# A patch-attention and delta-rule network on eight cores: projecting keys and queries by dimension, another order for the last pair, one weight table, another scratch layout

## What was changed

1. Keys and queries come out by dimension: the weights (64 columns of them) are stationary and the patches move, so the result needs no turning. The two patches of a pair stand in the two halves of the partitions, three groups of 64 dimensions side by side. Scores, maximum and exponential of pair t are done in step t, in a bank that alternates. Values keep the old form, with 192 columns.
2. The last pair is loaded as patches, query weights, key weights, value weights, and worked in that order; its softmax is done ahead of the tail.
3. Eleven transfers of small weights become one table.
4. The scratch of the inverse is laid out by token: the store scatters 64-byte pieces, the load reads whole rows.

```diff
-            def kv_chunk(t, k):
-                for e in range(2):
-                    last = mm(PS[64 * e:64 * e + 64, 0, 0:2 * ATT], xt[t % 2][:, k, 64 * e:64 * e + 64],
-                              w_kv[t % 2][:, e, :, k, :], k == 0, k == CH - 1)
...
-            def own_queries(t, k):
...
-            def turn_qk(a):
...
+            def pair_bank(t):
+                return 1 + t % 2
+            def keys(t, *groups):
+                if groups[0] == 0:
+                    pe.wait_ge(S[f"kv_in{t % 2}"], (t // 2 + 1) * 16)
+                    need(pe, "exp_ready", 2 * (t - 1))
+                for g in groups:
+                    for k in range(CH):
+                        for e in range(2):
+                            last = mm(PS[HD * e:HD * e + HD, pair_bank(t), HD * g:HD * g + HD], w_kv[t % 2][:, e, 0, k, HD * g:HD * g + HD],
+                                      xt[t % 2][:, k, 64 * e:64 * e + 64], k == 0, k == CH - 1)
+                return last
+            def queries(t):
...
+                            last = mm(PS[HD * e:HD * e + HD, pair_bank(t), at:at + T32], w_q[t % 2][:, e, k, HD * g:HD * g + HD],
+                                      xt[t % 2][:, k, 64 * e:64 * e + T32], k == 0, k == CH - 1)
+            def values(t, *parts):
...
+                        last = mm(PS[64 * e:64 * e + 64, 0, 0:ATT], xt[t % 2][:, k, 64 * e:64 * e + 64],
+                                  w_kv[t % 2][:, e, 1, k, :], k == 0, k == CH - 1)
+                if parts[-1] == CH - 1:
+                    last.then_inc(S["v_mm"], 1)
             def scores(a):
-                pe.wait_ge(S["qkT_ready"], 2 * a + 2)
-                need(pe, "exp_ready", 2 * a)
-                need(pe, "attnT_ready", a // CPAIRS)
+                pe.wait_ge(S["qkT_ready"], a + 1)
+                for g in range(DG):
+                    for e in range(2):
+                        dims, at = slice(HD * e, HD * e + HD), DG * HD + T32 * g
+                        last = mm(PS[T32 * e:T32 * e + T32, pair_bank(a), AT_SCORES:AT_SCORES + 64], pair_qk[dims, at:at + T32],
+                                  pair_qk[dims, HD * g:HD * g + HD], g == 0, g == DG - 1)
...
+            def last_step():
+                t, a = PAIRS - 1, PAIRS - 2
+                pe.wait_ge(S[f"x_in{t % 2}"], (t // 2 + 1) * 16)
+                queries(t)
+                between(t, 0)
+                turn_probs(a)
+                between(t, 1)
+                attend(a)
+                keys(t, 0, 1, 2).then_inc(S["tqk_mm"], 1)
+                between(t, 2)
+                scores(t)
+                between(t, 3)
+                pe.wait_ge(S["chain_in1"], 32)
+                values(t, *range(CH))
-            for t in range(PAIRS):
+            for t in range(PAIRS - 1):
                 a = t - 1
                 pe.wait_ge(S[f"x_in{t % 2}"], (t // 2 + 1) * 16)
-                pe.wait_ge(S[f"kv_in{t % 2}"], (t // 2 + 1) * 16)
-                need(pe, "kv_copied", t)
-                kv_chunk(t, 0)
-                kv_chunk(t, 1)
+                keys(t, 0, 1)
...
-                if a >= 0:
-                    turn_qk(a)
                 between(t, 0)
-                kv_chunk(t, 2)
-                kv_chunk(t, 3)
-                if a >= 0:
-                    scores(a)
-                between(t, 1)
-                kv_chunk(t, 4)
-                kv_chunk(t, 5)
-                own_queries(t, 0)
-                own_queries(t, 2)
+                keys(t, 2)
+                queries(t).then_inc(S["tqk_mm"], 1)
                 if a >= 0:
                     turn_probs(a)
-                own_queries(t, 4)
-                between(t, 2)
+                between(t, 1)
+                values(t, 0, 1, 2)
+                scores(t)
+                values(t, 3, 4, 5)
                 if a >= 0:
                     attend(a)
+                between(t, 2)
                 between(t, 3)
+            last_step()
             tail()
```

The tail of TensorE loses `turn_qk` and `scores` of the last pair, and `chunk(b, 32)` moves behind `attend(a)`. SyncE (refill of buffers, last pair, table, scratch), ScalarE and VectorE:

```diff
             def load_kv(t):
                 if t >= 2:
-                    sp.wait_ge(S["kv_mm"], t - 1)
+                    sp.wait_ge(S["v_mm"], t - 1)
...
+            def load_last():
+                t = PAIRS - 1
+                sp.wait_ge(S["v_mm"], t - 1)
+                load_rest(t)
+                sp.dma_start(w_kv[t % 2][:, :, 0, :, :], d["Wkv"][t][:, :, 0]).then_inc(S[f"kv_in{t % 2}"], 16)
+                sp.dma_start(w_kv[t % 2][:, :, 1, :, :], d["Wkv"][t][:, :, 1]).then_inc(S["chain_in1"], 16)
...
-            for dst, src in [(cw[:, 0, :], d["kqvT"][0:P]), (cw[0:R2, 1, :], d["kqvT"][P:ATT]),
...
-                sp.dma_start(dst, src).then_inc(S["cw_in"], 16)
+            sp.dma_start(weights[:, :], d["weights"]).then_inc(S["cw_in"], 16)
...
-                    sp.dma_start(i_dram.rearrange("h (b c) t -> (h b) c t", c=BLK), inv).then_inc(S["inv_stored"], 16)
+                    sp.dma_start(i_dram.rearrange("(b c) h t -> h b c t", c=BLK), inv).then_inc(S["inv_stored"], 16)
...
-                    sp.dma_start(d16, i_dram.rearrange("h r t -> r h t")).then_inc(S["scatter_done"], 16)
+                    sp.dma_start(d16, i_dram).then_inc(S["scatter_done"], 16)
...
             for t in range(PAIRS):                       # ScalarE
-                a = t - 1
                 between(t, 0)
-                if a >= 0:
-                    exponentials(a)
+                if t > 0:
+                    copy_probs(t - 1)
                 between(t, 1)
-                act.wait_ge(S["kv_mm"], t + 1)
-                need(act, "attn_mm", t - 1)
-                act.activation(kv[t % 2][:, :], PS[:, 0, 0:2 * ATT], ACT.Copy).then_inc(S["kv_copied"], 1)
...
+                exponentials(t)
+                copy_values(t)
...
             def add_biases(a):                           # VectorE
                 dve.wait_ge(S["tqk_mm"], a + 1)
                 need(dve, "scores_mm", a)
-                for ap, at, n, first in ((pair_kT, 0, 64, 2), (pair_qT, AT_QT, T32, 0)):
...
+                dve.tensor_tensor(pair_qk[:, :].rearrange("p (g b) -> p g b", b=T32), PS[:, 1 + a % 2, 0:QK].rearrange("p (g b) -> p g b", b=T32),
+                                  qk_bias[:, a, :].unsqueeze(2).to_broadcast([P, 3 * DG, T32]), ALU.add).then_inc(S["qkT_ready"], 1)
...
             for t in range(PAIRS):
-                a = t - 1
-                if a >= 0:
-                    add_biases(a)
                 between(t, 0)
-                if a >= 0:
-                    maximum(a)
-                    divide(a)
-                between(t, 1)
+                add_biases(t)
+                if t < PAIRS - 1:
+                    between(t, 1)
+                maximum(t)
+                divide(t)
+                if t == PAIRS - 1:
+                    between(t, 1)
```

More of the change, by code:

```diff
@@ L58 @@
 T32 = 32
[L59 to L63, removed]
+AT_PT, AT_ATTN = 64, 192
+DG = ATT // HD
+QK = DG * (HD + T32)
+AT_SCORES = QK
+PARAMS = (("consts", P, P + 2 * G + 2 + IMAGES), ("vecs", P, 16), ("att_bias", HALF, 4), ("mod_bias", P, 2), ("tok_g", P, ATT),
+          ("gamma", P, ATT), ("beta", P, ATT), ("bo", P, ATT), ("bqk", P, 3 * DG * PAIRS), ("bv", P, CHUNKS * ATT), ("lr", P, HEADS + HH),
           ("same_head", P, P), ("kn_g", P, HD), ("kn_b", P, HD), ("chain_b", P, 3 * HC), ("ffn_b2", HALF, 2))
+WEIGHTS = (("kqv_a", P, ALL), ("kqv_b", P, ALL), ("mod1a", P, 2 * MOD_PAIR), ("mod1b", P, 2 * MOD_PAIR), ("gate_a", P, ATT), ("gate_b", R2 + 1, ATT),
+           ("wo", P, HH * ATT), ("ffn1a", P, INNER), ("ffn1b", P, INNER), ("p1_w", P, CH * ATT))
 FOLDS = (("p2a", HALF, ATT), ("p2b", HALF + 1, ATT), ("b4r", HALF + 1, ATT), ("ffn_w2", HALF, 2 * INNER), ("ffn_wo", HALF, 2 * ATT))
@@ L115, in build @@
         n_dram = nc.dram_tensor("n_scratch", (HEADS, P, BLK), F32, kind="Internal").ap()
[L116 removed]
+        i_dram = nc.dram_tensor("i_scratch", (P, HEADS, BLK), F32, kind="Internal").ap()
         params = sb("params", [P, columns_of(PARAMS, "")[0]])
@@ L129, in build @@
         head_ones = cst[:, P + 2 * G:P + 2 * G + 2]
-        image_of_tile = cst[:, P + 2 * G + 2:P + 2 * G + 2 + IMAGES]
-        join_parts = cst[:, P + 2 * G + 2 + IMAGES:]
+        image_of_tile = cst[:, P + 2 * G + 2:]
         vecs = param("vecs")
@@ L138, in build @@
         tok_g, gamma, beta, ffn_bias = [param(n) for n in ("tok_g", "gamma", "beta", "bo")]
-        qk_bias = param("bqk").rearrange("p (a e m) -> p a e m", a=PAIRS, e=2)
+        qk_bias = param("bqk").rearrange("p (a g) -> p a g", a=PAIRS)
         bv_rows = param("bv").rearrange("p (j d) -> p j d", j=CHUNKS)
@@ L144, in build, with weight @@
         powers = sb("powers", [P, 3, HEADS])
-        p1w = sb("p1w", [P, CH, ATT])
+        weights = sb("weights", [P, columns_of(WEIGHTS, "")[0]])
+        def weight(name):
+            at, parts, width = columns_of(WEIGHTS, name)
+            return weights[0:parts, at:at + width]
+        p1w = weight("p1_w").rearrange("p (k d) -> p k d", k=CH)
```

(80 more changed lines are left out.)

29 lines of the change are left out of this document (7 added, 22 removed).

## The computation

```python
flat = x...reshape(64, N=64, 768)                     # 64 images, 64 patches
q = einsum('bnf,nfd->bnd', flat, Wq) + bq             # one 768x192 matrix per patch, also k, v
scores = einsum('bnd,cnd->nbc', q, k) / sqrt(192)     # among the 64 images, patch by patch
attn = einsum('nbc,cnd->bnd', softmax(scores), v)
att = layernorm(attn) + flat @ p1_w + p1_b
h = softmax(att @ w0 @ w1 @ w2 @ w3 @ w4 + ... + att @ p2_w + p2_b)
# then, on h: a 12-head delta-rule memory along 512 tokens with k, v, q projections,
# per-head layernorms, a gate and Wo; and a feed-forward with a layernorm at its end
```

## Baseline

| what | us |
|---|---|
| runs of the kernel | 529.78, 533.7, 557.99 (median 533.7) |
| profiled execution, its own time | 533.71 |
| its span on the slowest core (6) | 531.6 |
| spans of the eight cores | 515.1 to 531.6 |
| TensorE busy / VectorE busy | 424.4 (80%) / 210.1 (40%) |
| DMA | 142.48 MB, mean 268 GB/s |

### One profiled run, no edit

How to read it: one execution, slowest core, us unless ns; L and a number is a source line. 1 busy time by engine, 2 the same in 40 slices (tenths; PEclk the granted TensorE clock), 3 DMA queues, 4 the chain that set the end, 5 groups by cost and what they waited for, 6 DMA issues and landing times.

```text
span 531.6 us, 9879 instructions; the slowest of 8 cores (515.1 to 531.6 us)
## 1 busy us (share of the span) xinstructions
PE 424.4 (80%) x3988; PEld 256.4 (48%) x3988; DVE 210.1 (40%) x544; ACT 130.3 (25%) x359; POOL 83.5 (16%) x151
## 2 busy tenths in 40 slices
PE   0662999938896978978786999988459999988885
PEld 0221679734553434434343645545236545665573
DVE  0010120111688312535522257564122575677743
ACT  0000110101111243312120832212108322243622
POOL 0000000000300112304010034040000340415302
PEclk9966899987988989989796999999869999998898
DMA  8999999999997999999999889999967899001100
GB/s 247 324 346 332 340 337 329 219 350 331 327 309 272 341 343 321 305 337 287 326 328 337 277 305 321 334 308 336 307 254 264 258 324 365 11 1 17 25 9 16
DMA packets 30130, 142.48 MB, mean 268 GB/s; under 512 B 14420, under 2 KB 16405, under 8 KB 21141
## 3 DMA queue, kind: packets, MB, share of 16 engines
q1 hardware_dynamic: 30086, 141.85, 80.7%
HBM read 140.67 MB, written 1.18 MB: 267 GB/s over the span
## 4 chain that ended last, share of the span: by engine, by line
PE 42%; DMA 31%; DVE 10%; SPq 8%; issue 3%; POOL 2%; ACT 2%; POOLq 0%; DVEq 0%; ACTq 0%
PE PS L383 37%; DMA xt<-in_x 22%; SPq L333 6%; DMA i_scratch<-region 4%; PE PS L386 4%; DMA region<-n_scratch 3%; SPq L299 2%; POOL region L1164 2%; DMA n_scratch<-region 2%; PE PS L759 1%; DVE region L1457 1%; ACT probs L1049 1%; DVE region L1477 1%; DVE region L1471 1%; DVE cw_sum L1356 1%
## 5 line engine op out<-in xcount | busy, mean ns | idle before, releaser
L383 PE MATMUL PS<-w_kv,xt 128*64 128x384 f32 x768 | 160.9, 546 | 77.9 <-DMA xt<-in_x 77.9
L383 PEld LDWEIGHTS PS<-w_kv,xt 128*64 128x64 f32 x768 | 50.8, 148 | 135.9 <-DMA xt<-in_x 80.0
L383 PE MATMUL PS<-region 64*64 64x64 f32 (+6 forms) x1208 | 78.6, 275 | 1.5 <-DVE region L1657 0.5
L383 PEld LDWEIGHTS PS<-region 64*64 64x64 f32 (+4 forms) x1208 | 68.9, 148 | 6.7 <-issue 4.1
L1049 ACT ACTIVATE probs<-PS,nmax 32x64 f32<-32x64 f32 x64 | 19.5, 305 | 213.5 <-DVE nmax L1703 212.7
L1693 DVE TENSOR_TENSOR pair_kT<-PS,params 96x256 f32<-96x256 f32 x32 | 13.4, 419 | 118.2 <-PE PS L383 118.2
L1164 POOL TENSOR_TENSOR region<-region,powers 128x12 f32<-128x12 f32 (+4 forms) x31 | 46.5, 1500 | 65.0 <-DVE region L1537 53.2
L1235 POOL COPY x_own<-xt 128x48 f32<-128x48 f32 x64 | 13.5, 264 | 216.5 <-DMA xt<-in_x 158.6
L383 PE MATMUL PS<-w_q,xt 128*32 128x192 f32 x768 | 44.5, 335 | 0.0
L383 PE MATMUL PS<-cw,region 128*128 128x512 f32 (+5 forms) x96 | 37.9, 519 | 0.9 <-ACT region L1087 0.9
L383 PEld LDWEIGHTS PS<-w_q,xt 128*32 128x32 f32 x768 | 18.7, 109 | 24.0 <-issue 19.7
(11 more groups left out here) (246 smaller groups left out, 495.0 us busy)
## 6 DMA issues: line engine op xcount, KB each, us to landing
w_kv<-in_Wkv SPq DMA_DIRECT2D x32, 2304.0 KB, 13.8
w_q<-in_Wq SPq DMA_DIRECT2D x32, 1152.0 KB, 16.3
xt<-in_x SPq DMA_DIRECT2D x32, 384.0 KB, 13.0
region<-in_w SPq DMA_DIRECT2D x3, 2304.0 KB, 39.6
params<-in_params SPq DMA_DIRECT2D x1, 1217.0 KB, 19.2
cw<-in_kqvT SPq DMA_DIRECT2D x1, 1158.0 KB
region<-in_folds SPq DMA_DIRECT2D x1, 608.0 KB, 19.4
region<-in_w0T SPq DMA_DIRECT2D x1, 579.0 KB, 31.2
```

Of the source, the lines that this page charges most:

```text
L383: return nc.tensor.matmul(dst, lhsT, rhs, start=first, stop=last)
```

## Forecast, written ahead of the run

From about 300 us on TensorE was taken to set the pace. From 533.7 us, +6 for its longer work, -6 for evictions and slack, -4 for the last pair and -1 for table and scratch gave 529 us, between 514 and 541.

## Timing with the edit

Change in run time: +2.1%.

The kernel after took 543.38 us (median of 4 runs, 539.76 to 544.3) against 532.74 us before: 1.0206 times the time, with a 95% interval of 1.0131 to 1.0281. It is slower beyond the noise; whether by more than 2% stays open. The profiled execution has spans of 527.2 to 537.8 us on the eight cores (before 515.1 to 531.6).

The account below looks back on a forecast made before the run.

Parts of the forecast that it names:

- shorter PSUM evictions and slack for the softmax chain: In TensorE-bound pairs, shorter evictions and a whole step's slack for the softmax save 0.4 us a pair, 6 us in all.
- TensorE's work: In each pair's step, TensorE's work grows from 7.1 to 7.5 us, about +6 us over 16 TensorE-bound pairs.
- The last pair: At the end, scores before values take turns, half the chunk work and a wait off the attention's path, about -4 us.
- Table and scratch: One weight table and the scratch by token save about 1 us; small packets only move from a load to a store.
- The other side: In the steps, late bias addition and buffer release, 0.4 us on all 31 pairs: about 548 us; slower by over 2%: 0.15.

## Review

### Why the prediction was wrong

The prediction said 529 us, between 514 and 541, and gave slower by over 2% a chance of 0.15. The kernel took 543.4 us, 1.0206 times before. **The main cause is the projection with stationary weights: it makes TensorE's stream both longer and denser in instructions in a kernel where TensorE sets the pace.** With a third of the query products left out, the kernel went from 543.4 to 533.0 us; with the projection and the last pair as before, and only the table and the scratch changed, it took 522.4 us. So the projection with the last pair cost about 21 us, and the last pair's order is not it: undoing it left 547.3 us.

Places in the stream are given below by ScalarE's copy of a pair's values out of PSUM, pairs counted from 0, and in the mean of the eight cores.

**The step that failed: shorter PSUM evictions and slack for the softmax chain were to give back 0.4 us a pair, 6 us in all, which cancelled the cost of the longer work.** In the four steps from copy 26 on TensorE had 0.1 us of idle time in 45.8 before; there was nothing to give back. In the eight steps ahead of them it waited for VectorE for 1.9 us in all, 0.2 us a pair, and these waits did go (none in the kernel after). So about 2 us of the 6 were there. The prediction had credited to every pair a wait for the softmax of 0.58 us that it had read once, in the last step.

In its place came a wait that no row of before could show: TensorE pauses in the middle of runs whose operands are there, 15.8 us a core, against none before. Every one of these pauses ends where one 16 KB packet of TensorE's instructions ends and the next begins: numbered in order, at an instruction of TensorE whose number leaves 187 to 189 when divided by 256, with 258 instructions to a packet by the totals (15752 and 61). The 61 over 0.8 us end 0.8 to 1.7 us after such a packet has landed, and the packets went from 32 to 61. So the pauses are shown to be waits for instructions. What they cost is not isolated. With a third of the query products left out 13.0 us of pauses remained, and 10.6 us of loss against the kernel with about the same TensorE work in the old form (533.0 against 522.4), which has no pause; that the one makes up the other rests on the sizes. A run that should have added instructions alone ran without them.

The Trainium skill, "Runtime: NRT & Kernel Launch", section Instruction fetch mechanics, says that instructions are refilled in 16 KiB blocks through a DMA queue of the sequencer's own and calls the cost of a boundary mostly hidden. The size agrees with this trace (61 packets, 1.00 MB); the hiding holds for the kernel before and fails here, with pauses up to 3.7 us, and one of 2.95 us while the weights filled 97% of the DMA engines.

**TensorE's work: right in kind, the term too small.** The prediction took 0.4 us more a step, 7.5 instead of 7.1 us, from a nearest row of 0.0325 us an entry. From start to start it was 0.67 us (6.50 to 7.17). The rate was right (2.17 us for 72 query entries, 2.3 expected); the old form was taken as 0.6 us longer than it is, half of it in the two kinds of turns, which overlap (0.57 us, not 0.42 + 0.47 = 0.89). On 16 pairs that is 11 us instead of 6. In the stretch of 4 steps with no idle time the cost was even 1.1 us a step in the mean of the cores (50.2 against 45.7 us busy), partly because the granted clock was 0.98 there and 1.00 before. The Trainium skill, "TensorE: Matmul & The Clock Gate", section LDWEIGHTS, takes the duration of a weight load from the columns of the stationary operand, divided by 1.2 to give ns. Keys and queries both load 64 such columns, and halving the moving columns from 64 to 32 changed the 72 entries only from 2.30 to 2.17 us, which fits. By that formula a load would take 53 ns, an estimate from the page; the entries here, each with its load, followed each other every 30 ns, so the measured rate decides.

**The last pair: -4 expected, none found.** From copy 30 to the last chunk's attention it took 17.5 us before and 15.0 after, but from there to the end 66.7 before and 68.0 after. With the last pair loaded and worked like every other, the way from copy 26 to the end was as long, 134.6 us against 134.7. The timeline of the kernel after shows where it went:

```profile
467.24 2.09 PE L396 MATMUL PS<-region 128*64 128x64 f32 x64 [1.10 <-DVE region L1636]
469.26 0.27 PE L399 MATMUL PS<-params,probs 64*128 64x64 f32 x1
...
469.89 0.47 PE L396 MATMUL PS<-probsT,v 128*96 128x16 f32 x4
470.29 1.15 PE L396 MATMUL PS<-region 128*64 128x64 f32 x32
```

VectorE's round for the chunk now stands behind its softmax of the last pair, so TensorE waits 1.10 us for it. The part of the chunk's work that was moved off the path to the attention (1.15 us) runs right behind it, ahead of the turns that the tail needs next.

**Table and scratch: -1 expected, about 10 found.** The table alone gave nothing (ratio 1.0008). With the scratch by token as well the kernel took 522.4 us against 532.1, and two further kernels with both parts had ratios of 0.9792 and 0.9771, with intervals that end at 0.9918 and 0.9855. "The small packets only move from a load to a store" was the error: it matters which. A load in 64-byte pieces was followed by issues of patches that stood for 3.10 and 8.54 us in the middle of the stream, and TensorE waited for patches for 10.4 us between copies 18 and 26. With the pieces on the store, issues of patches behind the load stood for 0.40 and 0.33 us, the issue of keys and values behind the store for 5.37 us instead of 0.33, and TensorE waited for patches for 4.7 us. So the delay did not vanish; it fell on another transfer, where it cost less. The scratch was never timed alone, so its share with the table in place is what is shown.

**The other side: named, and the wrong reason.** The prediction gave a late bias addition and a late release of the buffers 548 us. From copy 18 to copy 30 TensorE did not wait for the bias addition at all. Holding the release 1.4 us longer in the old form left the time at 523.7 us. In the new form, values ahead of the queries, with an earlier release, gave 539.0 us, with too wide an interval to tell; its one trace reached copy 18 at 287.5 us, like the kernel with table and scratch alone (287.0) and ahead of the kernel after (293.1), and lost most of that again behind copy 26. So what the order inside a step costs in the first half of the stream is open.

### What to carry to other kernels

In a kernel that streams weights while TensorE is nearly full, count TensorE's instructions beside its microseconds: splitting a product into narrow pieces (36 products of 32 columns for 12 of 192) keeps the arithmetic and multiplies weight loads and instruction fetches. A credit for removed waits needs a row that shows those waits in the stretch that sets the time, not in one step. When small pieces cannot be avoided in a change of layout through DRAM, try both sides and look which transfer's issue stands behind them: here the kernel was about 6 us faster (523.7 against 530.0) with the pieces on the store.

### What the runs showed of the hardware that was not expected

- TensorE can pause for up to 4.3 us (3.7 in the kernel after) in the middle of a run of ready matmuls, and go on about 1.4 us after a 16 KB instruction packet has landed. It happened in all five kernels with the new projection (54 to 72 pauses over 0.8 us on eight cores) and in none of the five with the old one, and in all five only at every 256th of TensorE's instructions.
- Behind one such pause of 2.95 us the mean granted clock was 0.62 for 9 us, with 6.8 us of them at the level of 1.2 GHz instead of 2.4; the pause cost more than its length.
- With 1536 pieces of 64 bytes in a DRAM load, a transfer issued behind it held SyncE's queue for 8.54 us; with as many pieces in the store, one issued behind the store held it for 5.37 us, and the patches' issue right behind the load for 0.40 us.
